# Four order changes in a four-layer transformer kernel: norm transposes, a mixed copy, maxima parts and output copies

### Which function is being tuned?

```python
x = x + tanh(g_xattn[i]) * attention_i(_layernorm(x), ctx, ctx)
x = x + tanh(g_ffn[i])  * ffn_i(_layernorm(x))
```

```python
# layer 1: causal softmax attention of 16 heads, no weights (l1x)
attn = softmax(where(causal, q @ k.T / sqrt(16), -10000)); out = attn @ v
# layer 2: linear attention (l2x), followed by the self attention of its ffn part (l2a)
q_, k_ = relu((x @ Wq.T + bq) @ Wqf.T), relu((ctx @ Wk.T + bk) @ Wkf.T) * mask
v = ctx @ Wv.T + bv
out = ((q_ @ (k_.T @ v)) / (q_ @ k_.sum() + 1e-8)) @ Wo.T + bo
# layer 3: softmax attention on quantised projections, 4 key heads for 16 query heads (l3x)
attn = softmax(q @ k.T / sqrt(16)); out = bitlinear(layernorm(attn @ v))
```

### What does the change do?

Four things change, all of them in order and place; what is computed stays the same.

1. In l2x the norm's transposes stand ahead of `key_features(4)`, with five fillers before them in place of four.
2. Batch 0's mixed copy of l2x moves from `finish` into l2x's own ScalarE queue, so ahead of the rounding of the l2a weights.
3. In `small_head_attention` AHEAD is 18, so 23 units hold plain scores and not 24. The split of a group's maxima is at n % 4 == 2. The output copy is made by ScalarE, behind the next group's first exponential, and the copy of the next maxima follows it there. The fillers behind plain steps 3, 7 and 11 go.
4. In l1x GpSimd's bias of the l2 values waits for the second split, and their mask, now a function of its own, for the third.

```diff
--- before.py
+++ after.py
@@ -1319,7 +1319,7 @@
         outT, inv = sb("outT", [P, G, T]), sb("inv", [P, TT, H])
 
         STEPS = 8 * GROUPS
-        AHEAD = 16
+        AHEAD = 18
         units = [(b, g, kt) for b in range(B) for g in range(G) for kt in range(KTILES)]
         PLAIN_UNITS = (STEPS - AHEAD) // 2
 
@@ -1352,7 +1352,10 @@
             split_parts(pool, nc.gpsimd, c.pool_own, qT[:, 1, :], [q_parts[:, i, 1, :] for i in range(3)],
                         rest[:, 1, :]).then_inc(q_split.sem, 1)
             if beside is not None:
+                pool.wait_ge(m_split.sem, m_split.at(2))
                 beside.bias_l2_values(pool)
+                pool.wait_ge(m_split.sem, m_split.at(3))
+                beside.mask_l2_values(pool)
 
         def span(kt):
             return (P, P) if causal and kt == KTILES - 1 else (0, S)
@@ -1481,9 +1484,10 @@
             keep_busy(nc, c, 5, 3)
             for p in range(AHEAD):
                 plain_scores(p)
-                keep_busy(nc, c, 5, 1 if causal and p % 2 == 0 else 2)
                 if p in (3, 7, 11):
                     stack((p + 1) // 4)
+                else:
+                    keep_busy(nc, c, 5, 1 if causal and p % 2 == 0 else 2)
                 if p == 9:
                     turn_maxima(0)
             turned_scores(0)
@@ -1520,6 +1524,11 @@
             def keep_maxima(i):
                 act.wait_ge(m_transposed.sem, m_transposed.at(i + 1))
                 nc.scalar.copy(m_turned[:, i % 2, :], m_bf(i)).then_inc(m_kept.sem, 1)
+            def keep_out(n):
+                b, g, _ = units[n]
+                act.wait_ge(mixed.sem, mixed.at(n + 1))
+                nc.scalar.copy(outT[:, g, b * S:(b + 1) * S], ps[:, 4 + g % 2, 0:S]).then_inc(kept.sem, 1)
+
             for slot in range(H):
                 act.wait_ge(head_stacked.sem, head_stacked.at(slot + 1))
                 nc.scalar.copy(q_stack[0:STACK, slot, :], ps[0:STACK, slot % 4, :]).then_inc(q_kept.sem, 1)
@@ -1528,16 +1537,19 @@
 
             for n, (b, g, kt) in enumerate(units):
                 _, nq = span(kt)
-                if n % KTILES == 2 and n // KTILES + 1 < GROUPS:
-                    keep_maxima(n // KTILES + 1)
                 act.wait_ge(scoredT.sem, scoredT.at(n + 1))
                 if n >= 3:
                     act.wait_ge(mixed.sem, mixed.at(n - 2))
                 scores = flat(ps[:, 2 * (n % 2):2 * (n % 2) + 2, :]).rearrange("p (r q) -> p r q", r=4)[:, :, 0:nq]
                 probs = probsT[:, n % 3, :].rearrange("p (r q) -> p r q", r=4)[:, :, 0:nq]
                 nc.scalar.activation(probs, scores, ACT.Exp, scale=HD ** -0.5).then_inc(exped.sem, 1)
+                if kt == 0 and n > 0:
+                    keep_out(n - 1)
+                if kt == 0 and n // KTILES + 1 < GROUPS:
+                    keep_maxima(n // KTILES + 1)
                 if beside is not None and n >= len(units) - 5 and n < len(units) - 1:
                     beside.sign(act, n - (len(units) - 5))
+            keep_out(len(units) - 1)
 
         @block.vector
         def _(dve):
@@ -1591,17 +1603,14 @@
                 if n < PLAIN_UNITS:
                     maxima(AHEAD + 2 * n)
                     maxima(AHEAD + 2 * n + 1)
-                    if kt == KTILES - 1:
-                        split_maxima(n // KTILES + 2)
+                    if (AHEAD + 2 * n) % 8 == 6:
+                        split_maxima((AHEAD + 2 * n) // 8)
                 if beside is not None and n == PLAIN_UNITS:
                     beside.sums_of_weights(dve)
                 if beside is not None and n == PLAIN_UNITS + 2:
                     beside.means(dve)
                 if n in (PLAIN_UNITS + 4, PLAIN_UNITS + 5):
                     place(n - PLAIN_UNITS - 4)
-                if kt == KTILES - 1:
-                    dve.wait_ge(mixed.sem, mixed.at(n + 1))
-                    V.tensor_copy(outT[:, g, b * S:(b + 1) * S], ps[:, 4 + g % 2, 0:S]).then_inc(kept.sem, 1)
             for t in (2, 3):
                 place(t)
 
@@ -1794,9 +1803,9 @@
             c.x_ready(pe)
             key_features(3)
             c.l3_context.spread_largest(pe)
+            keep_busy(nc, c, 2, 5)
+            norm.tensor(pe, wait=False)
             key_features(4)
-            keep_busy(nc, c, 2, 4)
-            norm.tensor(pe, wait=False)
             key_features(5)
             key_values(0, 0)
             key_values(0, 1)
@@ -1889,11 +1898,11 @@
                 out, src = heads_of(b, 0)
                 act.wait_ge(out_done.sem, out_done.at(b + 1))
                 nc.scalar.copy(out, src).then_inc(out_act.sem, 1)
-
-        def finish(act):
             out, src = mixed_of(0)
             act.wait_ge(back.sem, back.at(1))
             nc.scalar.activation(out, src, ACT.Identity, scale=c.gate[:, 2:3]).then_inc(back_act.sem, 1)
+
+        def finish(act):
             for half in range(2):
                 act.wait_ge(seen.sem, seen.at(half + 1))
                 nc.scalar.copy(flat(c.x[:])[:, half * 2 * D:(half + 1) * 2 * D], ps[:, 6 + half, :]).then_inc(added.sem, 1)
@@ -2366,6 +2375,9 @@
         self.nc.gpsimd.tensor_tensor(c.l2_values[:, :, :, 0:HD], c.l2_values[:, :, :, 0:HD],
                                      bv.unsqueeze(1).broadcast_to([P, CT, H, HD]), ALU.add).then_inc(c.v_biased.sem, 1)
         self.nc.gpsimd.memset(c.l2_values[:, :, :, HD:HD + 1], 1.0).then_inc(c.v_biased.sem, 1)
+
+    def mask_l2_values(self, pool):
+        c = self.c
         pool.wait_ge(c.v_biased.sem, c.v_biased.at(2))
         pool.wait_ge(c.tables_loaded.sem, c.tables_loaded.at(48))
         self.nc.gpsimd.tensor_tensor(c.l2_values[:], c.l2_values[:], c.att_mask[:].unsqueeze(2).unsqueeze(3)
```

### Where does the old version spend its time?

The page is one execution under the profiler, slowest core; times in us unless marked ns, Lnnn a source line. Parts: engine busy times, 40 slices in busy tenths (PEclk is TensorE's granted clock), DMA queues, the critical chain, the costliest instruction groups (busy, mean ns, idle before and its releaser), DMA issues.

```text
span 835.4 us, 14188 instructions
## 1 busy us (share of the span) xinstructions
PE 782.3 (94%) x5088; PEld 574.1 (69%) x5088; DVE 534.7 (64%) x1172; ACT 313.2 (37%) x548; POOL 244.6 (29%) x149
## 2 busy tenths in 40 slices
PE   8888999899899989799999998999999999898998
PEld 4567888345578866588888886788887333347887
DVE  5787644777578555445655666775556688467754
ACT  1234443555443222333444433333331465513331
POOL 2614442400043444402222201343441300024441
PEclk9999999999999999999999999999999999999999
DMA  9801655000223104511111001222212000002220
GB/s 330 212 17 41 100 84 63 1 2 2 100 76 95 29 16 82 203 39 51 51 50 54 10 1 39 78 93 94 79 53 77 1 1 2 2 25 77 89 63 26
DMA packets 23140, 52.36 MB, mean 63 GB/s; under 512 B 3251, under 2 KB 7731, under 8 KB 23091
## 3 DMA queue, kind: packets, MB, share of 16 engines
q1 hardware_dynamic: 23091, 51.71, 22.2%
HBM read 49.01 MB, written 2.49 MB: 62 GB/s over the span
## 4 chain that ended last, share of the span: by engine, by line
PE 72%; DVE 12%; ACT 4%; issue 4%; POOL 4%; DMA 3%; SPq 2%; DVEq 0%; POOLq 0%; ACTq 0%
PE ps L1018 23%; PE ps L1029 12%; PE ps L2132 3%; PE ps L2095 3%; PE ps L2121 3%; PE ps L1412 2%; PE ps L161 2%; PE ps L1463 2%; PE ps L2048 2%; PE ps L2049 2%; PE ps L2050 2%; PE ps L1443 2%; PE ps L1002 1%; DMA l3x_q_stack<-l3x_m_turned 1%; DVE l2a_mix_top L2292 1%
## 5 line engine op out<-in xcount | busy, mean ns | idle before, releaser
L336 POOL TENSOR_TENSOR norm_rstd<-norm_var,minus_half 128x4 f32<-128x4 f32 (+1 forms) x10 | 11.2, 1118 | 230.0 <-DVE norm_var L385 209.9
L2175 POOL TENSOR_TENSOR l2a_w_rest<-l2a_w,l2a_w_top 128x1536 fp32r<-128x1536 f32 (+1 forms) x16 | 38.0, 2375 | 130.8 <-ACT l2a_w_top L2201 115.2
L1144 POOL TENSOR_TENSOR l2f_w_rest<-slots,l2f_w_top 128x768 fp32r<-128x768 f32 x25 | 47.9, 1918 | 64.9 <-ACT l2f_w_top L1076 54.5
L161 PE MATMUL ps<-zero_bf 128*128 128x512 bf16 x242 | 63.6, 396 | 2.9 <-POOL ones_row L190 2.9
L1564 DVE TENSOR_REDUCE l3x_top<-ps 128x1 f32<-128x512 f32 x64 | 43.1, 690 | 10.9 <-PE ps L1412 10.8
L1564 DVE TENSOR_REDUCE l1x_top<-ps 128x1 f32<-128x384 f32 x64 | 38.8, 622 | 16.1 <-PE ps L1416 15.8
L2286 DVE COPY l_kT<-ps 128x384 f32<-128x384 f32 x32 | 16.4, 552 | 42.7 <-PE ps L2107 42.7
L161 PEld LDWEIGHTS ps<-zero_bf 128*128 128x128 bf16 x242 | 23.3, 101 | 29.1 <-issue 5.2
L1144 POOL TENSOR_TENSOR l0f_w_rest<-slots,l0f_w_top 128x768 fp32r<-128x768 f32 x16 | 31.6, 1981 | 37.0 <-ACT l0f_w_top L1076 35.5
L1144 POOL TENSOR_TENSOR l3f_w_rest<-slots,l3f_w_top 128x768 fp32r<-128x768 f32 x16 | 30.6, 1920 | 38.8 <-ACT l3f_w_top L1076 32.9
L1018 PE MATMUL ps<-h_top,l2f_w_top 128*128 128x512 f32 x100 | 39.8, 398 | 0.3 <-POOL l2f_w_rest L1144 0.3
(11 more groups left out here) (466 smaller groups left out, 2380.0 us busy)
## 6 DMA issues: line engine op xcount, KB each, us to landing
slots<-in_moe_w SPq DMA_DIRECT2D x55, 384.0 KB, 3.1
l2a_w<-in_l2a_w SPq DMA_DIRECT2D x8, 768.0 KB, 4.5
k_stack<-in_fp_w SPq DMA_DIRECT2D x8, 384.0 KB, 12.4
k_stack<-l0x_k_bounce SPq DMA_DIRECT2D x12, 256.0 KB
l2a_w<-in_l2a_w SPq DMA_DIRECT2D x8, 256.0 KB, 3.0
z<-in_fp_s SPq DMA_DIRECT2D x4, 384.0 KB
k_stack<-in_fp_s SPq DMA_DIRECT2D x4, 384.0 KB
l0x_k_bounce<-l0x_k_parts SPq DMA_DIRECT2D x3, 512.0 KB, 5.0
```

What stands on the lines that cost most here:

```text
L161: nc.tensor.matmul(c.ps[:, bank, :], c.zero_bf[:, 0:P], c.zero_bf[:], start=True, stop=True, skip_group_check=True)
L1144: nc.gpsimd.tensor_tensor(w_rest[:, slot, :], slots[:, slot, :], w_top[:, slot, :], ALU.subtract)\
L2175: nc.gpsimd.tensor_tensor(w_rest[:, slot, lo:hi], w[:, slot, lo:hi], w_top[:, slot, lo:hi], ALU.subtract).then_inc(cut.sem, 2)
```

### How long did it take before?

| | |
|---|---|
| Time of the launch, median of 3 runs | 839.55 us (837.21 to 839.81) |
| The profiled execution, its own time | 837.18 us |
| Its span from first to last instruction | 835.4 us |
| TensorE (PE) busy | 782.3 us, 94%, x5088 |
| VectorE (DVE) busy | 534.7 us, 64%, x1172 |
| ScalarE (ACT) busy | 313.2 us, 37%, x548 |
| GpSimd (POOL) busy | 244.6 us, 29%, x149 |
| Chain that ended last | PE 72%, DVE 12%, ACT 4%, POOL 4%, DMA 3% |

### What was expected?

TensorE was taken to stall on VectorE and a DMA in the loops, on l1x's long split and at the l2 join. Terms -3.4 (join), -2.6 (l1x), +0.6 (l3x) gave -5.4 us: 834.1 on the median, range 829.5 to 838.4.

### Faster or slower?

The kernel now needs 0.94% less time.

The changed kernel takes 831.69 us (median of four runs, 830.23 to 832.03); on the same chip the kernel before takes 839.68 (837.21 to 840.59). The ratio is 0.9906 with a 95% interval of 0.9882 to 0.9930: under one per cent, but clear of no change, and 8.0 us by the medians. The rest of the 8.0 lies between runs: the profiled execution of before, 837.18 us, lies 2.5 us under the median of the four.

The account below looks back on a forecast made before the run.

Parts of the forecast that it names:

- l2 join: l2x into l2a: first queries 3.4 us sooner, bounds -2.2 to -3.7, limited by GpSimd's power waiting behind the weights' remainder.
- A: The forecast itself, chance 0.55: 834.1 us on the median, own range 832 to 836.5.
- l1x stall: l1x before the loop: VectorE's 3.11 us split instruction becomes 0.17; first mix 4.2 us sooner, bounds -2.1 to -4.5.
- -3.45, -0.9: l1x before the loop: 3.45 us from the removed stall, about 0.9 from the clock and ScalarE's table load.
- Rival E: GpSimd's moved instructions in l1x hit the next split and cost 2.9 us again: 837.0; chance 0.04.
- The loop: Groups of small_head_attention: new waits replace old stalls; period 7.41 to 7.63 us in l3x, 7.29 to 7.72 in l1x.
- 0.55 + 0.37: l3x loop: us per group saved as TensorE's stalls before the turn and before the next group's scores go.
- First group: +0.35 and +0.45: Loop's first group: extra us booked besides five full groups, 0.35 in l3x and 0.45 in l1x.
- B: The split costs nothing in the loop, groups of 6.5 to 6.8 us: 829.6; chance 0.13.
- C: The l2 join stays put, queries waiting for weights or GpSimd, the 3.4 us lost: 837.5; chance 0.11.
- D: Loop waits cost 0.4 us more per group than worked out, in 12 groups: 838.9; chance 0.12.
- F: The loop loses the full clock and the kernel gets slower, 846 with four low-clock groups; chance 0.05.

Follow-up runs that it names:

- e1: Kernel before, with only GpSimd's bias and mask of the l2 values waiting for the second and third split of maxima; 833.45 us, ratio to before 0.9946.
- e6: Kernel before, with only batch 0's mixed copy of l2x moved ahead of the cast of l2a's first weights; 833.51 us in one run.
- e2: Changed kernel with its third part (the rework of small_head_attention) undone, GpSimd's waits and both l2x edits kept; 830.55 us, ratio to before 0.9912.
- e4: Kernel before with both l2x edits only, transposes ahead of the fifth key features and the mixed copy sooner; 834.4 us, ratio to before 0.9954.
- e3: Changed kernel with TensorE's turn of the next maxima moved ahead of the plain step and mix of the group's second unit; 821.93 us, ratio to before 0.9805.
- e10: Changed kernel with GpSimd's two waits for the splits taken out; 837.05 us, ratio to before 0.9975.
- e5: Kernel before, with only l2x's norm transposes moved ahead of the fifth key features; 841.14 us in one run.
- e9: e3 with l2a's first weights issued ahead of l3x's key transfers and the l2x transposes edit undone; 821.59 us, ratio to before 0.9803.
- e7: e3 with GpSimd's norm power ahead of the weights' remainder and ScalarE's copy of sums ahead of the weights' cast; 819.6 us, ratio to before 0.9772.

### Why was the prediction right, and where it wasn't?

**The sum.** -5.4 us were forecast on the profiled execution and -5.3 read between the two spans. That they agree so closely is luck: the l2 join gave 1.25 us less than forecast, and the two loops cost 1.36 less (+0.34 for +1.7). The median moved by 8.0, and 831.69 lies in the range, 2.4 us under the forecast of 834.1. It lies in the whole range only, and 0.3 us under A's own, "832 to 836.5". That range doesn't come out of the bounds written beside the terms either: with them the sum reaches from 833.4 to 837.6.

**The l1x stall: right.** -4.2 forecast, -4.12 measured. But the split of it was off. The pieces "-3.45, -0.9" belong to the waits, which alone give -3.95 (e1), and 1.31 of these are a low clock that not every execution has behind the same stall (e6). Against such an execution the changed kernel gains 2.81 us here. The fillers and the two plain steps were booked at +0.15 together and give -0.16 (e2). Rival E is excluded: no first instruction of a split in l1x takes over 172 ns, and none over 174 in e1.

**The l2 join: over-sized.** "The power can't start before 341.4, so the gain ends at 3.7 us" was right as a mechanism: the power does follow the remainder at once. The step took the landing of the weights from one trace, 35.7 us behind the variance. In the profile after it came at 36.9, and the issue was at 29.0 both times, so the power came only 2.61 us sooner and not 3.7; in e4 the landing was at 36.0, and 3.03 us arrived. With the issue at 29.0 to 29.4 it came at 35.4 to 36.4 in the six traces without the third part of the change, and at 36.9 to 37.1 in the three with it whose cast waited for it (after, e3, e10). Whether this is the transfer's own spread or follows from the change is open. The clock behind TensorE's gap took 0.46 us, where 0.3 was booked. The prediction also booked the two edits as one, and didn't see that the transposes had no share in it. It takes e5, e6, and e9 to see that. The Trainium skill's "SBUF — State Buffer", section "SBUF: two separate sides", cited in the prediction, bears on this join rather than on the loop: by it, GpSimd's remainder and VectorE's normalisation exclude each other where they meet, if VectorE's runs in a two-port mode, which no view shows. The 3.43 us in e7 agree: that instruction starts 0.14 us behind GpSimd's 3.42 us one and ends 0.15 us behind it.

**The loop.** The waits stand where they were forecast: the second mix until the exponential (0.61 us for 0.7 in l3x, 0.36 for 0.45 in l1x), a plain step until VectorE (0.21 to 0.23 for 0.45), none at the turn or at the DMA. Periods are 7.57 and 7.65 for 7.63 and 7.72. Here two misses cancel: in l3x the waits are 0.33 us shorter than forecast, but the period only 0.06, so the rest of the group is 0.26 us longer than the 6.49 that taking off "0.55 + 0.37" leaves. e3 takes 6.58 with no idle time in these groups. What failed is "First group: +0.35 and +0.45". By the turns only five groups run at the new period: in l3x 667.47 to 705.29 is 5 x 7.564, and the distance from the first mix to the turn ahead of them is 0.89 us in both kernels. So the term was counted though it isn't there. The last group takes 6.17 us in l3x (705.29 to 711.46) and 6.31 in l1x, where it took 7.43 and 7.29: -1.26 and -0.98 for -1.35 and -1.2. The third part costs 0.7 us in all, not 2.3 (e2).

**Rivals.** B is excluded by the periods, but e3 shows that its 6.5 to 6.8 us are there to be had in l3x, from another cause than B's. C is excluded by e4, D by the periods, and F by a granted clock of 1.00 in both loops.

**Why the medians are 8.0 apart and the traces 5.3** is settled in part. The time of the kernel before follows the mean granted clock of the execution. Of its 43 executions timed beside the experiments, the 30 with 0.990 or more took 835.8 to 838.5 us, and the 10 with 0.986 or less 840.1 to 843.8. The one that was profiled, and on which the forecast was made, had 0.990; the four of the changed kernel all had 0.994 and lie within 1.8 us of each other. So the kernel before loses clock in some executions, and two places are seen in the traces: behind l1x's stall (0.70 in before from 158 to 162 us, 1.00 in e6) and in l2x's projection (0.72 in before from 338.4 to 343.5, 0.55 in e5, full clock in e1). The change takes away the gap of TensorE ahead of both. Which of them made the three slower ones of before's four was not measured, since only one execution was traced. Beside the experiments, on other chips, the medians of before were 1.3 to 2.1 us lower, and by them the gain would be 5.9 to 6.7 us.

### What carries over to other kernels?

An edit that shortens a chain pays nothing while the join waits for another chain: write down the order in which the joiners arrive, and first move what arrives last. Here that was a transfer queued behind others on SyncE. Where a copy waits on an in-order engine for another engine's short instruction, put that instruction as early as its inputs allow: moving one call up made the two loops 10 us shorter (e3), where the rework of the same loops had given nothing by itself (e2); the move was not run without that rework. And beside a long GpSimd instruction, look for a VectorE instruction that takes many times its median.

### What was not expected of the hardware?

One idle gap can cost about twice itself, and the same gap doesn't always cost the same. TensorE's 2.77 us in e10 was followed by mean clocks of 0.50 and 0.78 in the two windows from 158 to 166 us, and the stretch was 6.05 us longer than without the stall. A gap of 2.07 us in the same place was followed by 0.70 in the kernel before, and by 1.00 in e6. Ahead of the projection a gap of 2.67 us in e1 was followed by the full clock, one of 2.77 us in the kernel before by 0.72. The length of the gap alone didn't tell which it would be.
